# Expert weights loaded piece by piece between the query transfers of layer 0, their gate products in layer 0's loop, and two filler matmuls fewer

## The edit

The loads of `w2_1` become five pieces of three or four columns, that of `b2_row` stays whole, and the tails from `W_GATE` on become four pieces. These ten are issued behind the query transfers of slots 3, 5, 7, 9, 11, 13 and 17, 19, 21, 23. The gate products 9 to 19 move into the loop, one in each of slots 18 to 28. The fillers around the second half of layer 0's second norm go from 3 and 2 to 2 and 1.

```diff
+GATE_SLOT = 18
+W2E_CUTS = (0, 4, 8, 12, 15, NM1)
+WG_CUTS = (W_GATE, W_GATE + 580, W_GATE + 1156, W_GATE + 1732, NWT)
+LOAD_SLOT = (3, 5, 7, 9, 11, 13, 17, 19, 21, 23)
...
+            def expert_load(i):
+                if i < len(W2E_CUTS) - 1:
+                    lo, hi = W2E_CUTS[i:i + 2]
+                    sp.dma_start(w2_1[:, lo:hi, :], w2_e[:, lo:hi, :]).then_inc(s["w2e_in"], 16)
+                elif i == len(W2E_CUTS) - 1:
+                    sp.dma_start(b2_row[:, :, :].rearrange("p e d -> p (e d)"), b2.partition_broadcast(P)).then_inc(s["w2e_in"], 16)
+                else:
+                    i -= len(W2E_CUTS)
+                    tails_in(WG_CUTS[i], WG_CUTS[i + 1], NGR, "wg_in")
...
             for k in range(NSLOT):
...
-            sp.dma_start(w2_1[:, :, :], w2_e).then_inc(s["w2e_in"], 16)
-            sp.dma_start(b2_row[:, :, :].rearrange("p e d -> p (e d)"), b2.partition_broadcast(P)).then_inc(s["w2e_in"], 16)
-            tails_in(W_GATE, NWT, NGR, "wg_in")
+                if k in LOAD_SLOT:
+                    expert_load(LOAD_SLOT.index(k))
+
             sp.wait_ge(s["cols_v"], 4 * NMOD)
...
                 if i == GATED0:
-                    pool.wait_ge(s["w2e_in"], 32)
+                    pool.wait_ge(s["w2e_in"], 16 * len(W2E_CUTS))
...
                 max_parts(k)
                 if k - 8 in range(GATED0):
                     gate_products(k - 8)
+                if k - GATE_SLOT in range(GATED - GATED0):
+                    gate_products(GATED0 + k - GATE_SLOT)
             rstd_of(1, 0)
             tails_normalised(1, 0)
             pool.wait_ge(ln[1]["zr"], TU)
-            for i in range(GATED0, GATED0 + 3):
-                gate_products(i)
             rstd_of(1, 1)
             tails_normalised(1, 1)
             pool.wait_ge(ln[1]["zr"], T)
-            for i in range(GATED0 + 3, GATED - 3):
-                gate_products(i)
             rstd_of(2, 0)
...
             pool.wait_ge(ln[2]["zr"], T)
-            for i in range(GATED - 3, GATED):
-                gate_products(i)
...
             up_tails(0, (0, 2, 4, 1, 3))
-            keep_warm(4, 3)
+            keep_warm(4, 2)
             transpose_main(1, 1)
             transpose_tails(1, 1)
-            keep_warm(4, 2)
+            keep_warm(4, 1)
             pe.wait_ge(s["gated"], GATED0)
             pe.wait_ge(s["ones_h"], 1)
             down(0)
...
-            pe.wait_ge(s["wg_in"], 16)
+            pe.wait_ge(s["wg_in"], 16 * (len(WG_CUTS) - 1))
```

## The computation

```python
# block 0
h = modulate(layer_norm(x, ln1_w, ln1_b), sh_msa, sc_msa)
x = x + g_msa[:, None, :] * attention(h, wq, wk, wv, wo, wo_b)
h = modulate(layer_norm(x, ln2_w, ln2_b), sh_mlp, sc_mlp)
h = gelu(h @ fc1_w + fc1_b) @ fc2_w + fc2_b
x = x + g_mlp[:, None, :] * h
# block 1, after its attention
cw = jnp.sum(one_hot(topk_idx, 4) * softmax(topk_logits)[..., None], axis=1)
hmid = gelu(einsum('tc,ech->eth', xf, w1) + b1[:, None, :])
eo = einsum('eth,ehc->etc', hmid, w2) + b2[:, None, :]
moe = einsum('te,etc->tc', cw, eo).reshape(B, N, C)
return x + g_mlp[:, None, :] * moe
```

## Baseline

| what | before |
|---|---|
| time, median of 2 runs | 152.01 us |
| time of the profiled execution | 150.02 us |
| span of the profiled execution, slowest core (core 1) | 148.5 us |
| spans of the eight cores | 144.2 to 148.5 us |
| busy: TensorE, VectorE, ScalarE, GpSimd | 87%, 64%, 55%, 39% |
| GpSimd idle before its 32 casts of the maximum, L440 | 21.8 us |
| one gate product of 128x288, L432 | 792 ns |
| share of the chain that ended last: the load of `b_row` | 7.0% |
| share of that chain: SyncE's query transfers, L370 | 4.1% |
| issue to landing: load of `w` (1296 KB), `b_row` (288 KB), `w_tail` (1154 KB) | 8.6, 10.4, 14.6 us |

### Its profile

One profiled execution on the slowest core, in us unless ns is written; L12 is line 12 of the kernel. 1 busy time (PEld: TensorE's weight loads), 2 busy tenths in 40 slices (PEclk: granted clock), 3 DMA queues, 4 the chain that ended last, 5 costly groups with the idle time before them and its releaser, 6 DMA issues.

```text
span 148.5 us, 4052 instructions; the slowest of 8 cores (144.2 to 148.5 us)
## 1 busy us (share of the span) xinstructions
PE 128.5 (87%) x1173; PEld 73.0 (49%) x1173; DVE 94.8 (64%) x254; ACT 81.1 (55%) x172; POOL 57.4 (39%) x173
## 2 busy tenths in 40 slices
PE   5679989889998997888899789989888998869993
PEld 2245643443332333533456368954345576329882
DVE  0494779999889898895735225365969862134511
ACT  4415784566987887666860311246776968200410
POOL 7383578735742222136000884068076220032000
PEclk9999999999999999999999968999999999999999
DMA  5899600111111111010299600810000000000000
GB/s 92 211 267 296 151 9 18 27 27 22 27 26 25 24 22 24 20 24 16 81 276 153 258 0 0 268 52 4 0 0 2 4 0 7 0 2 4 0 0 20
DMA packets 7765, 9.13 MB, mean 62 GB/s; under 512 B 5456, under 2 KB 6336, under 8 KB 7360
## 3 DMA queue, kind: packets, MB, share of 16 engines
q1 hardware_dynamic: 7744, 8.88, 23.1%
HBM read 7.75 MB, written 0.07 MB: 53 GB/s over the span
## 4 chain that ended last, share of the span: by engine, by line
PE 47%; DVE 15%; issue 13%; DMA 10%; POOL 6%; SPq 5%; ACT 1%; DVEq 0%; POOLq 0%; ACTq 0%
DMA b_row<-in_b 7%; DVE nmx L833 6%; SPq L370 4%; PE ps L988 4%; PE ps L1100 4%; PE ps L1454 4%; PE ps L1143 3%; PE ps L1417 3%; PE ps L1121 3%; PE ps L1364 3%; PE ps L1351 3%; DMA X<-in_x 3%; PE ps L1013 3%; PE ps L1211 2%; POOL rstd L389 2%
## 5 line engine op out<-in xcount | busy, mean ns | idle before, releaser
L615 ACT ACTIVATE arena<-ps 128x512 f32<-128x512 f32 x64 | 34.7, 595 | 11.7 <-PE ps L1121 10.2
L833 DVE TENSOR_REDUCE nmx<-ps 128x2 f32<-128x1024 f32 x32 | 38.0, 1218 | 2.7 <-PE ps L1100 2.3
L988 PE MATMUL ps<-warm 128*128 128x512 bf16 x75 | 22.9, 410 | 2.6 <-DVE warm L764 1.6
L1143 PE MATMUL ps<-arena,vS 128*32 128x256 f32 x256 | 17.5, 385 | 1.8 <-DVE o_tok L801 0.6
L440 POOL CAST qk<-nmx 128x2 bf16<-128x2 f32 x32 | 6.1, 192 | 21.8 <-DVE nmx L833 21.4
L1121 PE MATMUL ps<-qmT,kqT 64*128 64x256 bf16 x128 | 12.5, 271 | 1.1 <-ACT arena L615 1.0
L1100 PE MATMUL ps<-kqT 64*128 64x512 bf16 x64 | 12.4, 384 | 0.7 <-DVE kqT L791 0.5
L988 PEld LDWEIGHTS ps<-warm 128*128 128x128 bf16 x75 | 7.4, 106 | 10.8 <-issue 7.4
L389 POOL TENSOR_TENSOR rstd<-ve,minus_half 128x2 f32<-128x2 f32 (+1 forms) x7 | 4.9, 696 | 19.5 <-DVE ve L712 19.5
L553 ACT ACTIVATE hT<-ps,ab_b,ab_a 128x256 f32<-128x256 f32 (+1 forms) x6 | 3.3, 546 | 14.6 <-PE ps L995 10.6
L1143 PEld LDWEIGHTS ps<-arena,vS 128*32 128x32 f32 x256 | 6.8, 108 | 8.2 <-issue 6.0
(11 more groups left out here) (193 smaller groups left out, 241.4 us busy)
## 6 DMA issues: line engine op xcount, KB each, us to landing
w<-in_w_e SPq DMA_DIRECT2D x1, 1296.0 KB, 8.6
w_tail<-in_w_tails SPq DMA_DIRECT2D x1, 1154.0 KB, 14.6
w_m<-in_w SPq DMA_DIRECT2D x1, 1152.0 KB, 5.4
w_m<-in_ada_cols SPq DMA_DIRECT2D x1, 870.0 KB, 9.6
qmT<-qk SPq DMA_TRANSPOSE x32, 2.2
wq_m<-in_wqkv SPq DMA_DIRECT2D x2, 216.0 KB, 8.1
w_m<-in_w SPq DMA_DIRECT2D x1, 320.0 KB, 10.4
arena<-in_ada_cols SPq DMA_DIRECT2D x1, 290.0 KB, 5.7
```

What stands on the lines that cost most here:

```text
L615: act.activation(prob0[:, g % NPROB, 2 * (n % 2) + hh, 2 * cp:2 * cp + 2, :].rearrange("p c q -> p (c q)"), ps[:, EX_BANK + v % NEX, :], A ...
L833: v.tensor_reduce(nmx[:, k, :], ps[:, b:b + 2, :], AX.X, ALU.max, negate=True).then_inc(a0["m_max"], 1)
L988: mm(ps[:, bank, :], warm[:, 0:P], warm[:, :], start=True, stop=True)
L1143: last = mm(ps[RG * h:RG * (h + 1), PV_BANK[g], 0:SU], vS[:, hg, c, h, :], prob0[:, g % NPROB, h, c, :], start=(c == 0), stop=(c == T - 1) ...
```

## Forecast, written ahead of the run

TensorE and VectorE pace layer 0's loop; the gain is in the handover: 148.5 - 1.7 - about 1.3 = 145.5 us, loop cost 0.3. Profiled 150.02 less 2.7 is 147.3; with scatter 148.0 us, range 146.0 to 150.8.

## Measured

Slower: a run takes 2.4% more time than it did.

The change makes the kernel slower: 153.44 us (median of 11 runs, 152.22 to 156.09) against 149.5 us (median of 10), a ratio of 1.0244 with a 95% interval of 1.0201 to 1.0288. The kernel before ran 2.5 us faster in these rounds than in the two runs that were known first. The profiled execution of the changed kernel took 153.81 us; its slowest core is core 5 with 152.3 us, and the eight spans go from 147.5 to 152.3.

A forecast was written before the change was run, and what follows sets the result against it.

The forecast's parts named there:

- What bounds the handover: After layer 0's loop: GpSimd waits for b_row before the second rstd, which could begin some 1.7 us sooner.
- The clock dip behind the handover: Behind the handover wait on the slowest core: a clock dip that should go with the idle time, about 1.3 us.
- The cost in the loop: In layer 0's loop: ten issues of about 0.5 us join 32 transposes in one queue; charged only 0.3 us.
- The bytes ahead of a transfer: In the loop's transfer queue: about 0.3 MB ahead of a transpose may add 1 us to its 2.2 us landing.
- The eleven gate products: In the loop on GpSimd: products of 0.79 us fit into 21.8 us idle, delaying a few by some tenths.
- The forecast's own rival: Loop transposes queue behind wide loads, exponential scores wait ten times about 0.6 us; 6 us lost, 153.0 us; chance 0.08.

## Review

### Why the prediction was wrong

The forecast was 148.0 us, with a range of 146.0 to 150.8; the kernel took 153.44 against 149.5 before. The main cause: the ten loads share SyncE's queue with the 32 query transfers, which had almost filled it. The transfers fell up to 6 us behind the query tiles that GpSimd had ready (their lag), TensorE waited 4.1 us for transposed queries in the mean of the cores (0.2 before), and its clock fell to 1.2 GHz after the waits. Ten loads of 4 KB put into the otherwise unchanged kernel cost 2.7 us by themselves (152.81 against 150.09), and issuing the same real loads from ScalarE took the loss away (149.69 against 150.09).

How much room the queue had before the change, on the slowest core: SyncE's waits for the parts of the query tiles that GpSimd writes (us in total, times, longest).

```profile
SPq L367 <- POOL qk L442: 17.2, 13, 12.4
```

Step by step:

- What bounds the handover, the stretch between the two rstd of layer 0's second norm. The forecast said that GpSimd holds back the second rstd for a load, 1.7 us on the slowest core. This held: the second rstd now follows the first by 14.26 us on every core, where it was 16.08 on that core. But four of the eight cores had no such wait before, so in the mean it was worth 0.7 us.
- The clock dip behind the handover. The forecast gave it 1.3 us of the slowest core's time and took it to go with the wait. It was worth about 1.6 us (before the change, core 1 took 64.0 us from the second rstd to the end and the other cores 62.4), and after the change no core has a dip there. That the wait caused it is not shown: core 4 had the same wait before (16.09 us from rstd to rstd) and no dip. In the profiled execution of the changed kernel the clock dips in the loop on every core, and on cores 5 and 6 also later, where their last part takes 62.4 and 63.5 us instead of 61.9.
- The cost in the loop, put at 0.3 us. This is the step that failed: it was 5.1 us. The forecast took the five slots (about 7 us) between a transfer and the scores that read it as slack for each transfer by itself, and held that the change does not touch what paces the loop. But the transfers are issued one behind another at 1.24 us, in slots of 1.44 us, so the queue had only 0.2 us a slot to give back, and each load wanted about 0.6 us in every second slot. Lag therefore adds up from load to load instead of being absorbed. The trace of the kernel before had the number: on the slowest core SyncE waited 17.2 us for GpSimd's parts, 12.4 of them before the first transfer, so in the loop the queue rested 4.8 us (3.1 to 4.8 on the eight cores). Issues of 1.1 us suggest more room than that, but each is followed by a gap of about 0.15 us, and a few last 1.3 to 2.6 us. A queue that rests 4.8 us cannot take in ten issues of 0.6 us. On core 5 of the changed kernel the lag grew from 0.1 us at slot 3 to 2.6 at slot 14, and then two long issues (2.86 and 2.01 us) brought it to 5.9 and TensorE to a wait of 3.20 us. How the 5.1 us divide among the used-up rest, the long issues that then found none, and the slow clock was not isolated.
- The bytes ahead of a transfer, put at up to 1 us each. For most this was about right: a transfer right behind a load landed in 2.8 us in the median, where it was 2.3, but one in ten took about 4.9 us or more. It is the smaller part: with the loads issued by ScalarE the loop loses 1.3 us, not 5.1.
- The eleven gate products were to fit into GpSimd's idle time. They did: with products and fillers moved back and only the loads left in the loop, the kernel is not faster (154.38 us).
- The forecast's own rival, at 153.0 us, named the cause, transfers that queue behind the loads and scores that wait. The chance given to a slower kernel was 0.08. It spread the loss over ten waits of 0.6 us; the trace shows two to four waits on a core, the longest 3.3 us.

What the slow clock cost is read from the traces and was not isolated. On the changed kernel's core 5 the loop is 7.6 us longer than that core's was before, and the waits explain 5.6; the other 2 us go with 10.2 us at half the clock. The Trainium skill, "TensorE: Matmul & The Clock Gate", section "Part 1: The HAM clock gate", lists two states of the gate, 1.2 and 2.4 GHz. The traces agree: core 5 showed 0.50 of the full clock in one stretch and 1.00 ahead of it and behind it. With only the loads moved, the one core without a slow stretch in the loop took 49.1 us for it with 3.5 us of waits, 3.1 us over the median of the kernel before.

The Trainium skill, "DMA: Bandwidth & Descriptors", section "Issuing engines are not separate DMA queues", says that issuing from several engines at once "will only save the time on the sequencer it takes to initiate the DMA, which is usually small relative to the DMA itself". The first half agrees with these runs: with ScalarE issuing the loads, the query transfers landed no sooner (2.5 to 2.9 us in each core's median, 2.3 to 2.4 in the changed kernel, where SyncE issues all). The word "usually" is where this kernel differs: a query transfer lands in 2.2 us and its issue is half of that, and taking the loads' issues off the queue brought the loop's loss from 5.1 us to 1.3.

### What to carry to other kernels

Before adding transfers to a queue that feeds a loop, sum the issues of one period, old and new, with the gaps between them, and compare with the period: a latency slack of five slots does not help a queue whose throughput is already used up. Splitting three loads into ten spreads the bytes but multiplies the issues, and an issue cost this queue the same at 4 KB as at 288 KB. Fewer and larger pieces were not tried. If the loads must lie in the loop, another engine's queue may carry them; here that took the loss away but gave no gain (149.69 us against 150.09). An early load is worth no more than the wait that it removes on the slowest core.

### What the runs showed of the hardware

- A plain load of 128 rows keeps SyncE's queue 0.55 to 0.59 us when it is issued between transposing transfers, whether its rows have 32 bytes or 2304; issued from ScalarE's queue it took 0.33 to 0.53 us. Some take longer: in the changed kernel the fourth of the ten took 1.3 to 1.6 us on six of the eight cores.
- Among the transposing transfers, most of which take 1.08 to 1.10 us to issue, a few take 1.3 to 3.7 us. In every run, the kernel before included, most of them sit near the tenth, the sixteenth and the twenty-fourth transfer, somewhat earlier when loads are mixed in. What they wait for is not known from these traces.
- A transfer of `b2_row` (288 KB, one row of the source given to all partitions) landed in 4.9 us in the loop on core 5, the pieces of `w2_1` of the same size in 3.4 to 3.6 us; over the eight cores 4.1 to 6.3 against 3.0 to 5.2 us.
